# Eight-core fused block: products, copies and a table load of a two-slot pipeline in another order, row copies on ScalarE

**Profile.** How to read it: one execution, slowest core, us unless ns; L and a number is a source line. 1 busy time by engine, 2 the same in 40 slices (tenths; PEclk the granted TensorE clock), 3 DMA queues, 4 the chain that set the end, 5 groups by cost and what they waited for, 6 DMA issues and landing times. The chain is left out here.

```text
span 1836.9 us, 45491 instructions; the slowest of 8 cores (1828.2 to 1836.9 us)
## 1 busy us (share of the span) xinstructions
PE 1597.5 (87%) x17925; PEld 916.8 (50%) x17925; DVE 1404.2 (76%) x2222; ACT 1355.3 (74%) x2571; POOL 637.0 (35%) x1010
## 2 busy tenths in 40 slices
PE   4599999999999997577888779658999999999996
PEld 2122222222222224456666557535777777777775
DVE  4899999999999963688873535357878788788772
ACT  3189999999999996445553444226989899898995
POOL 1010011101111010022222413148778787777771
PEclk8599999999999998789999989879999999999998
DMA  6300010000000002100000310010100111010000
GB/s 203 100 1 1 2 37 2 2 4 35 2 2 2 2 1 71 34 1 1 1 1 1 73 41 6 16 42 20 39 14 14 39 26 49 16 50 14 2 2 9
DMA packets 60804, 44.88 MB, mean 24 GB/s; under 512 B 26788, under 2 KB 55912, under 8 KB 59824
## 3 DMA queue, kind: packets, MB, share of 16 engines
q1 hardware_dynamic: 59008, 41.19, 7.9%
q10 hardware_dynamic: 1584, 0.79, 0.2%
HBM read 33.76 MB, written 8.19 MB: 23 GB/s over the span
## 5 line engine op out<-in xcount | busy, mean ns | idle before, releaser
L880 DVE TENSOR_REDUCE fa_mxb<-fa_pM 128x2 f32<-128x1024 f32 x512 | 587.3, 1215 | 18.5 <-PE fa_pM L760 18.5
L868 ACT ACTIVATE fa_pexp<-fa_pS 128x512 f32<-128x512 f32 x1024 | 542.9, 597 | 33.9 <-PE fa_pS L798 19.6
L810 PE MATMUL fa_pO<-fa_pexp,A_vst 128*32 128x256 f32 x4096 | 330.8, 391 | 8.0 <-ACT fa_oS L860 5.8
L760 PE MATMUL fa_pM<-A_kst,A_qst 51*128 51x512 bf16 x1024 | 256.9, 396 | 30.6 <-DVE fa_mxb L880 19.0
L798 PE MATMUL fa_pS<-A_qst,A_kst 51*128 51x512 bf16 x1024 | 277.6, 386 | 1.7 <-ACT A_qst L848 1.7
L699 POOL CAST fa_mpart<-fa_mx 128x4 bf16<-128x4 f32 x64 | 12.4, 194 | 518.1 <-DVE fa_mx L884 518.1
L2422 POOL TENSOR_TENSOR D_qc<-D_qc,D_qs 128x256 f32<-128x256 f32 x256 | 177.9, 729 | 2.8 <-DVE D_ss L2324 2.7
L798 PEld LDWEIGHTS fa_pS<-A_qst,A_kst 51*128 51x128 bf16 x1024 | 69.0, 93 | 218.5 <-ACT fa_pexp L868 172.7
L810 PEld LDWEIGHTS fa_pO<-fa_pexp,A_vst 128*32 128x32 f32 x4096 | 84.2, 108 | 178.1 <-issue 115.5
L2049 PE MATMUL D_pj<-D_wqk,D_xs 128*128 128x512 f32 x256 | 139.9, 636 | 4.6 <-DVE D_xs L2311 2.8
L2457 POOL TENSOR_TENSOR D_qn<-D_qc,D_rn 128x512 f32<-128x512 f32 x128 | 129.6, 1045 | 0.2 <-POOL D_qc L2422 0.2
(11 more groups left out here) (308 smaller groups left out, 3158.6 us busy)
## 6 DMA issues: line engine op xcount, KB each, us to landing
stack_parts<-A_parts SPq DMA_DIRECT2D x24, 256.0 KB, 3.5
D_wqk<-L_ffn_Wqkv SPq DMA_DIRECT2D x6, 1024.0 KB, 7.0
D_wv<-L_ffn_Wqkv SPq DMA_DIRECT2D x6, 512.0 KB, 8.5
D_wo<-L_ffn_Wo SPq DMA_DIRECT2D x6, 512.0 KB, 3.6
A_qst<-stack_parts SPq DMA_DIRECT2D x12, 192.0 KB
A_kst<-stack_parts SPq DMA_DIRECT2D x12, 192.0 KB
D_w<-L_ffn_W SPq DMA_DIRECT2D x6, 341.0 KB
reorder<-Y SPq DMA_DIRECT2D x8, 128.0 KB, 1.8
```

What stands on the lines that cost most here:

```text
L760: last = nc.tensor.matmul(pair_bank(i)[:, r, :], qst[rows, gi % 2, jj, q0:q0 + P], kst[rows, gi % 2, jj, kb * 512:(kb + 1) * 512], start=T ...
L810: last = nc.tensor.matmul(pO[32 * j:32 * j + 32, cols], vst[:, n // NQ % 2, kt, j, :], pe_[:, kt % 2, j, cols], start=(kt == 0 and half == ...
L868: nc.scalar.activation(pe_[:, kt % 2, j, :], score_bank(place["scores", n, kt, j]), ACT.Exp, scale=float(HD0) ** -0.5).then_inc(e_sb, 1)
L880: nc.vector.tensor_reduce(mxb[:, qt, 2 * jj:2 * jj + 2, kb], pair_bank(i), AX.X, ALU.max).then_inc(max_sb, 1)
```

**Starting point.**

| | before |
|---|---|
| time, median of 3 runs | 1840.24 us (1840.11 to 1853.71) |
| the profiled execution | 1838.74 us |
| its span, core 0 (the slowest) | 1836.9 us |
| spans of the cores | 1828.2 to 1836.9 us |
| TensorE busy over the span | 1597.5 us (87%) |
| VectorE busy | 1404.2 us (76%) |
| ScalarE busy | 1355.3 us (74%) |
| GpSimd busy | 637.0 us (35%) |
| 850 to 870 us, inside the fused block: TensorE, VectorE, ScalarE | 15.06, 16.58, 10.31 us of 20 |
| 870 to 890 us: TensorE, VectorE, ScalarE | 17.38, 17.63, 10.78 us of 20 |
| granted TensorE clock from 810 to 930 us | 1.00 |

**Task.**

```python
def fp4_quant_dequant(x):                       # along the last dimension, blocks of 16
    xb = x.reshape(shape[:-1] + (shape[-1] // BLOCK, BLOCK))
    scale = jnp.maximum(jnp.max(jnp.abs(xb), axis=-1, keepdims=True) / 6.0, 1e-12)
    idx = jnp.searchsorted(_MID, jnp.abs(xb / scale))
    return (_GRID[idx] * jnp.sign(xb / scale) * scale).reshape(shape)
...
gate, y = fp4_linear(x, w_gate), fp4_linear(x, w_up)       # x is (tokens, 128), 352 hidden
return fp4_linear(_silu(gate) * y, w_down)
...
def _mha(x, wqs, wks, wvs, pw, pb, g, b):                  # x is (windows, 32, 128)
    attn = jax.nn.softmax(jnp.einsum('mhqk,mhsk->mhqs', q, k) / jnp.sqrt(dk), axis=-1)
    out = jnp.einsum('mhqs,mhsv->mhqv', attn, v) - v
    return _layernorm(out.reshape(m, l, h * dv) @ pw + pb + x, g, b)
...
x = x + _L0_ffn_ref(_layernorm(x), ...)
x = x + _L1_attn_ref(_layernorm(x), ...)                   # begins with _mha
```

**Patch.** TensorE: the down products of the chunk before move from the end of the even slot to the odd slot, behind the features 0 and 1 and the token turn. In an odd slot the turn of the rows comes ahead of the projection, as in the even slots, so the projection also waits for the copy of these rows. ScalarE takes the row copies (`x_copy`) over from VectorE, copies the turned tokens (`quants_T`) ahead of the table load for silu, and copies the turned inner layer (`hidden_T`) ahead of the exps (`probabilities`).

```diff
--- before.py
+++ after.py
@@ -1276,6 +1276,8 @@
                     features(t - 1, 1)
                 if has(odd, NCH):
                     turn_x(odd)
+                if has(odd - 1, NCH):
+                    downs(odd - 1)
                 if one:
                     features(t - 1, 2)
                 if has(odd, NCH):
@@ -1292,13 +1294,12 @@
                     scores(t - 1)
                 if two:
                     attend(t - 2)
+                if odd >= 0 and has(t + 1, NT):
+                    x_transpose(t + 1, t - 4)
                 if three:
-                    project(t - 3, t + 1 if odd < 0 else t)
-                if odd >= 0 and has(t + 1, NT):
-                    x_transpose(t + 1, t - 3)
+                    project(t - 3, t + 1)
                 if has(even - 1, NCH):
                     turns(even - 1)
-                    downs(even - 1)
 
         @block.scalar
         def _(act):
@@ -1328,6 +1329,11 @@
                 for i in range(CT):
                     act.wait_ge(g_ps, upto(c, CT, i - CT + 1))
                     nc.scalar.activation(gs[:, i, :], pF[:, i, 0:F0], ACT.Silu).then_inc(g_sb, 1)
+
+            def x_copy(t):
+                act.wait_ge(x_T, upto(t))
+                act.wait_ge(scored, upto(t - 3))
+                nc.scalar.copy(xs[:, t % 3, :], x_bank).then_inc(x_s, 1)
 
             def signs_of_x(c):
                 act.wait_ge(n_in, upto(c))
@@ -1372,8 +1378,8 @@
                     copies(t - 1, 0)
                     copies(t - 1, 1)
                 if has(odd, NCH):
+                    quants_T(odd)
                     nc.scalar.preload_act_table_set("silu_and_others")
-                    quants_T(odd)
                 if one:
                     copies(t - 1, 2)
                 if has(odd, NCH):
@@ -1385,8 +1391,12 @@
                     root_n(odd - 1)
                 if odd >= 0 and has(odd + 1, NCH):
                     root_x(odd + 1)
+                if odd < 0 and has(t + 1, NT):
+                    x_copy(t + 1)
                 if has(odd, NCH):
                     signs_of_h(odd)
+                if odd >= 0 and has(t + 1, NT):
+                    x_copy(t + 1)
                 if odd == 0:
                     for s in range(MERGE_STEPS):
                         act.wait_ge(merge_ps, s + 1)
@@ -1400,10 +1410,10 @@
                     for n, to in enumerate(weights_T):
                         act.wait_ge(w_ps, n + 1)
                         nc.scalar.copy(to, pF[0:to.shape[0], n % 2, 0:to.shape[1]]).then_inc(w_sb, 1)
+                if has(even - 1, NCH):
+                    hidden_T(even - 1)
                 if one:
                     probabilities(t - 1)
-                if has(even - 1, NCH):
-                    hidden_T(even - 1)
 
         @block.gpsimd
         def _(pool):
@@ -1499,11 +1509,6 @@
                     last = nc.vector.tensor_scalar(E[:, c * CT + i, :], X[:, c * CT + i, :], mv_n[:, i, 0:1],
                                                    rs_n[:, i:i + 1], ALU.subtract, ALU.mult)
                 last.then_inc(normed, 1)
-
-            def x_copy(t):
-                dve.wait_ge(x_T, upto(t))
-                dve.wait_ge(scored, upto(t - 3))
-                nc.vector.tensor_copy(xs[:, t % 3, :], x_bank).then_inc(x_s, 1)
 
             def maximum(t):
                 dve.wait_ge(scored, upto(t))
@@ -1545,8 +1550,6 @@
                     spread_hidden(even - 1)
                 if two:
                     turn_probabilities(t - 2)
-                if odd < 0 and has(t + 1, NT):
-                    x_copy(t + 1)
                 if has(even - 1, NCH):
                     quantise_hidden(even - 1)
                 if has(even, NCH):
```

**Predicted.** VectorE was taken to set the pace in the middle of the fused block. Per pair -1.0 + 2.5 + 0.5 = +2.0 us, +10 over five odd slots, about 2 at the start: 1852 us, 0.65% more, range 1837 to 1864 us.

**After the run.** Change in run time: +1.3%.

| | before | changed |
|---|---|---|
| median of 4 executions | 1846.97 us | 1879.01 us (1858.73 to 1881.64) |
| ratio to before | | 1.0133, 95% interval 1.009 to 1.0177 |
| ratio, second comparison | | 1.0071, 95% interval 1.0049 to 1.0092 |
| profiled execution, its span | 1838.74, 1836.9 us | 1877.27, 1875.1 us |
| VectorE busy | 1404.2 us | 1402.8 us |

The change makes the kernel slower by 0.7% in one comparison and 1.3% in the other. Executions in which one die fell far behind are left out of every ratio; of the first four experiments too few others were left for a ratio, so these are read from their traces, on cores with no long stretch of lower clock.

What follows compares the result with a forecast made beforehand.

Steps and rivals of the forecast that it cites:

- VectorE's late attention sum: Odd slot: projection waits for rows_norm, the turn and its copy, so VectorE's attention sum starts 2.5 us later.
- What the row copies give back: VectorE sheds 0.29 + 0.48 us in the odd slot, about 0.2 in the even: 1.0 us a pair.
- The stretch from the token turn to the gates: Down products, 1.60 us, enter this 2.49 us stretch holding TensorE's 1.16 us wait; gates and gated product come 0.5 us later.
- waiting only a few tenths at a time: Middle of the fused block: VectorE sets the pace and has only waits of a few tenths of a us.
- the wait would move to the token turn: TensorE's 2.90 us wait ahead of the down products mostly moves to the token turn, which VectorE's rounded tokens release anyway.
- The sum: Per pair of slots -1.0 + 2.5 + 0.5 = +2.0 us; five odd slots make +10, the start about 2.
- 2 for the start: Slots of the start, where the down products also come later for VectorE, add about 2 us.
- the fifth of the forecast's pairs: One of five odd slots with the whole load (chunk, projection, rows still to turn), counted at +2.0 us a pair.
- The range: Whole kernel: 1837 to 1864 us; faster by over 1% 0.04, within 1% 0.76, slower by over 1% 0.20.

Runs made afterwards that it cites:

- second comparison: The changed kernel itself run again, beside the kernel before and the one with both waits filled on the same chip; ratio to before 1.0071 (1.0049 to 1.0092).
- first four experiments: Changed kernel with: token-turn wait filled; row turn behind projection again; down products back in even slot; both TensorE moves undone. Block times 297.0, 289.7, 290.5 to 290.8, 273.8 us.

**Why the prediction came out wrong.**

The prediction said 1852 us, 0.65% slower, with a range up to 1864 us. The kernel was slower, by 1.3% in the first comparison, with a median of 1879 us outside the range, and by 0.7% in the second. The main cause of the loss that every core has is the order of the products on TensorE: the projection of each odd slot now waits for rows that are only just normalised, so that VectorE's attention sum waits 2.53 us for it, and the waits that the new order opens on TensorE let its clock fall. From the first gates to the last projection the changed kernel takes 297.5 us, before 286.4; with the two moves on TensorE undone, and the odd slot's row copy back at the end of the slot, it takes 273.8. The moves thus cost 24 us, of which some 7 are the lower clock (290.3 us with the waits filled), and the rest of the change wins 13. What put the median above 1864 us is a second loss: one pair of cores ended some 30 us behind the others after long stretches at 0.76 to 0.81 of the clock, and the cause of these is open.

- **VectorE's late attention sum.** The forecast was 2.5 us a pair of slots, from rows_norm to the turn, the copy and the projection. Measured: VectorE waits 2.53 us there, and from rows_norm to the attention sum 6.4 us pass (844.89 to 851.26), before 3.8 (842.88 to 846.64). Right.
- **What the row copies give back.** The forecast was 1.0 us a pair. From the attention sum of the odd slot to the token turn 17.2 us pass (851.26 to 868.44), before 18.1 (846.64 to 864.78). Right.
- **The stretch from the token turn to the gates: the first step that failed.** The prediction put the down products in it and added 0.5 us, counting them at their old 1.60 us. It was 2.5 us before. With TensorE's waits filled it is 2.50 (864.58 to 867.08): the new order by itself costs nothing here. In the changed kernel it is 3.81 us (868.44 to 872.25), because the products behind the 4.17 us wait run at a lower clock: 2.04 us for the down products and in other pairs 2.76, against 1.50; the stretch of that pair is 4.59 us (902.64 to 907.23). VectorE's wait ahead of the gated product grew from 0.96 to 2.16 us; the prediction had read VectorE as waiting only a few tenths at a time. It saw that the features would run ahead and that the wait would move to the token turn, but priced that wait as free.
- **The sum.** Forecast +2.0 us a pair for five pairs, 2 for the start and +12 in all. Measured +1.65 a pair from the order (32.3 with the waits filled, 30.65 before) and +1.9 from the clock (34.2). In all +11.1 us in the block: +1.5 before the first projection, +14.2 over four pairs, -4.6 in the last slots, where the fifth of the forecast's pairs lies: a gain that the prediction did not have. Some 2.6 us of it stand with both moves undone too (71.8 us from the ninth projection to the last, 74.4 before); the rest is not explained. Two missed terms nearly cancelled, so the total fits the undisturbed cores (1.0071 is +13 us) by luck and not for the reasons given.
- **The range: the second step that failed, and the one that put the median outside.** It had no term for one pair of cores being held at a lower clock. In the profiled execution cores 2 and 3 had the clock at 0.76 to 0.81 in the block and at 0.81 from 1300 to 1400 us. Core 2 lost 13.8 us in the block against core 4 (311.3 and 297.5) and 17.5 us in the last stage (570.9 and 553.4 us from its first to its last projection of queries and keys), and the slowest core sets the time. Whether the change makes such stretches likelier is open: inside the block they appeared in three kernels, all with the moved down products (the changed kernel, the one with a single wait filled, and the one with only the down products moved), and not in the profiles with the down products in their old place; but a second profile of the changed kernel and the one with both waits filled had none, and in the last stage they also appeared with both moves undone.

That TensorE's idle time is what lowers the short stretches of clock is shown: products that nothing reads, put into both waits, brought the granted clock to 1.00 and the kernel from 1.0071 to 1.0009 of the time before, on the same chip. Filling only the longer wait changed next to nothing (297.0 us against 297.7), as the slow stretch moved to the projection, which then took 5.44 us in place of 3.81. The Trainium skill, "TensorE: Matmul & The Clock Gate", section "HAM oscillation — how this bites in real kernels", describes the pattern: a wait between bursts of matmuls sends the array back to 1.2 GHz, and each burst begins slowly, on every turn of the loop. The traces agree with that pattern: in the changed kernel the clock was 0.50 of full speed, 1.2 GHz, from 870 to 872 us, behind the 4.17 us wait, and the filled kernel, at 1.00, is 1.6 us or more quicker in each of the four pairs.

**What to carry to other kernels.**

Here, moving work ahead of a wait on TensorE did not use the wait but collected it in one place (2.90 and 1.16 us became 4.17); if another engine sets the pace, look at what runs behind the gathered wait and price it at the lower clock. Before putting a producer ahead of a consumer in one shared bank, look up when the producer's input is ready in that same slot: here it came 2 us after the consumer used to start, and VectorE, which set the pace, got its sum 2.5 us later. Of a change with several parts, measure the parts: here the copies and the order on ScalarE were worth 13 us of the block, hidden under 24 us of loss.

**What the hardware showed that was not expected.**

- More work made the kernel faster: up to 23 unneeded products in each odd slot won 0.6% of the whole time, since they kept the clock at 1.00.
- One filled wait of two is worth nothing (297.0 us against 297.7). Behind the same wait of 1.95 us the projection took 3.81 us in the changed kernel and 5.44 with the longer wait filled. In the kernel before, single waits of 2.90 and 1.16 us a pair left the clock at 1.00, while with the turn of the rows moved alone a wait of 2.30 us was followed by a projection of 5.44 us. The length of one wait does not tell whether the clock falls.
- A lower level of 0.81 can hold for 100 us on two neighbouring cores while another core of the same die runs at 1.00 (cores 2 and 0, 1300 to 1400 us). The Trainium skill, "TensorE: Matmul & The Clock Gate", section "Seeing it yourself", tells of a peak-current limiter at 13/16 of the clock that takes a whole die. The level agrees with the 0.81 of these rows. The extent does not in this profile, as cores 0 and 1 kept a mean clock of 0.943 and 0.945 over the whole span, cores 2 and 3 0.915; with only the down products moved, all four cores of one die had the low level in the block, and two of the other die with them.
